# A two-layer graph transformer kernel: four weight matrices added to the sparse product's items on chip

### What does this kernel compute?

```python
# x: 1250 x 1024, 20000 edges (src, dst, edge_weight), dst ascending
def _L0_gnn_ref(x, nnz_weight, bias, edge_index):
    row, col = (edge_index[0], edge_index[1])
    W = jnp.zeros((1024, 1024)).at[row, col].add(nnz_weight)
    return x @ W.T + bias
...
xn = _layernorm(x, axis=-1)
x = x + _L0_gnn_ref(xn, edge_weight, L0_gnn_bias, edge_index) + _L0_mix_ref(xn[None], ...)[0]
x = x + _L0_ffn_ref(_layernorm(x, axis=-1)[None], L0_ffn_rhs)[0]
...   # second layer: graph convolution by edge counts, attention, mixture of experts
```

### What was edited?

The copies are stored in the layout of the product's items: the scatter index is changed from `dst * 1024 + src` to one in which item `src // 128` holds 128 rows of 1024, by six more operations of VectorE in the first stage. The three joins in DRAM are gone. An item is loaded from copy 0, and GpSimd then issues three adding transfers into `raw`, one from each of the copies 1, 2 and 3, each waiting for the one before it on the same buffer; they are done for two items side by side. For items 0 and 1 this is at the end of `out0`, for the pairs 2-3, 4-5 and 6-7 in `sparse`, ahead of the split of the pair's first item.

```diff
--- before.py
+++ after.py
@@ -130,8 +130,7 @@
         cnt_flat = dram("cnt_flat", [TT * P * NT + P, 1])
         cnt_s = cnt_flat[0:TT * P * NT, :].rearrange("(j p f) o -> j p (f o)", p=P, f=NT)
         w_flat = [dram(f"w_flat{n}", [D * D + P, 1]) for n in range(CHAINS)]
-        w_rows = [w[0:D * D, :].rearrange("(r f) o -> r (f o)", f=D) for w in w_flat]
-        wg_s = w_rows[0].rearrange("(k p) (m f) -> m p k f", p=P, f=P)
+        w_items = [w[0:D * D, :].rearrange("(m p f) o -> m p (f o)", p=P, f=D) for w in w_flat]
         key_s = dram("key_s", [ERP, 2 * EP])
         key_flat = key_s.rearrange("r e -> (r e)")
         att_s = dram("att_s", [KT, P, NT])
@@ -151,7 +150,7 @@
         w_zeroed, c_zeroed = lasting("weight_matrices_zeroed"), lasting("count_matrix_zeroed")
         keys_out, sets_in = lasting("edge_keys_stored"), [lasting(f"edge_set_in{n}") for n in range(2)]
         w_added, c_added = [lasting(f"weights_added{n}") for n in range(CHAINS)], lasting("counts_added")
-        w_joined = lasting("weight_matrices_joined")
+        w_all_added = lasting("all_weights_added")
 
         spare = {}
 
@@ -227,7 +226,8 @@
             rows_i = raw[0:ERP, 0, 0:4 * EP].bitcast(I32)
             rows_f = raw[0:ERP, 1, 0:4 * EP]
             src_i, dst_i, high_i = (raw[0:EP, 0, 512 + ET * n:512 + ET * n + ET].bitcast(I32) for n in range(3))
-            srcf, dstf, lowf, highf = (tmp[0:EP, 3, ET * n:ET * n + ET] for n in range(4))
+            src_tile_i, dst_tile_i = (raw[0:EP, 1, 512 + ET * n:512 + ET * n + ET].bitcast(I32) for n in range(2))
+            srcf, dstf, lowf, highf, src_tile, dst_tile = (tmp[0:EP, 3, ET * n:ET * n + ET] for n in range(6))
             marks_high = tmp[0:EP, 0:3, :].rearrange("p a b -> p (a b)")[:, 0:ET * NDW // 2].bitcast(BF16)\
                 .rearrange("p (t f) -> p t f", f=NDW)
             edges_in, rows_in, keyed = sem("p_edges"), sem("p_edge_rows"), sem("p_keys")
@@ -277,7 +277,13 @@
                         last.then_inc(marked, 1)
                     link(dve.scalar_tensor_tensor(ed.key, dstf, float(NT), srcf, ALU.mult, ALU.add))
                     dve.tensor_scalar(ed.c_key, ed.key, ed.c_spare, None, ALU.subtract)
+                    dve.tensor_scalar(src_tile_i, src_i, 7, None, ALU.logical_shift_right)
+                    link(dve.tensor_scalar(dst_tile_i, dst_i, 7, None, ALU.logical_shift_right))
+                    dve.tensor_copy(src_tile, src_tile_i)
+                    link(dve.tensor_copy(dst_tile, dst_tile_i))
                     dve.scalar_tensor_tensor(ed.w_key, dstf, float(D), srcf, ALU.mult, ALU.add)
+                    link(dve.tensor_tensor(src_tile, src_tile, dst_tile, ALU.subtract))
+                    link(dve.scalar_tensor_tensor(ed.w_key, src_tile, float(P * D - P), ed.w_key, ALU.mult, ALU.add))
                     link(dve.tensor_scalar(ed.inside, srcf, float(D), None, ALU.is_lt))
                     dve.tensor_scalar(ed.w_key, ed.w_key, ed.w_spare, None, ALU.subtract)
                     link(dve.scalar_tensor_tensor(ed.inside, dstf, float(D), ed.inside, ALU.is_lt, ALU.mult))
@@ -343,11 +349,7 @@
 
             def load(n, q, source, size):
                 sp.wait_ge(split, n + 1)
-                if len(source.shape) == 4:
-                    sp.dma_start(raw[:, q % 2, 0:size].rearrange("p (k f) -> p k f", f=P),
-                                 source.rearrange("a p k f -> (a p) k f")).then_inc(raw_in[q % 2], 16)
-                else:
-                    sp.dma_start(raw[:, q % 2, 0:size], source.rearrange("a p f -> (a p) f")).then_inc(raw_in[q % 2], 16)
+                sp.dma_start(raw[:, q % 2, 0:size], source.rearrange("a p f -> (a p) f")).then_inc(raw_in[q % 2], 16)
 
             ahead = carried["items"]
             if ahead:
@@ -943,7 +945,7 @@
             return spare["kept"][:, k - 4, :] if early == KT and k >= 4 else tmp[:, k % 4, :]
 
         def product(name, items, bias, k_tiles=KT, per=ITEM, parts=1, load=None, prep=None,
-                    fetch=0, fetch_from=None, sums=False, following=None, late=None, store=None, beside=None, split_here=True):
+                    fetch=0, fetch_from=None, sums=False, following=None, late=None, store=None, beside=None, split_here=True, item_parts=(), following_parts=()):
 
 
 
@@ -954,6 +956,7 @@
             ready, x_in, fetched = sem(name + "_resident"), sem(name + "_x_in"), sem(name + "_rows_fetched")
             summed, rows_out = sem(name + "_summed"), sem(name + "_rows_out")
             cast, pool_cast = sem(name + "_item_cast"), sem(name + "_item_rounded")
+            parts_in = [sem(f"{name}_item_parts{s}") for s in range(2)]
             x_pieces = [] if split_here else [sem(f"{name}_x_piece{n}") for n in range(KT)]
             kp, count = k_tiles // parts, KT * parts
             then = (following, ITEM, (count - 3 + SLOTS, count - 2 + SLOTS)) if following is not None else None
@@ -966,20 +969,53 @@
 
                 @block.gpsimd
                 def _(pool):
-                    if split_here:
+                    if split_here and not item_parts:
                         stream_split(pool, name, count, per, raw_in, split, used, lambda i, q: i * 4 + q + 1, 4,
                                      then=then, beside=None if beside is None else lambda n: beside(pool, n))
+                        return
+
+                    def complete(items, parts):
+
+                        for n in items:
+                            pool.wait_ge(raw_in[n % 2], 16 * (n // 2 + 1))
+                        for m, part in enumerate(parts):
+                            for n in items:
+                                if m:
+                                    pool.wait_ge(parts_in[n % 2], 16 * ((n // 2 - 1) * len(parts) + m))
+                                pool.dma_start(raw[:, n % 2, :], part[n % count], accum_op=ALU.add).then_inc(parts_in[n % 2], 16)
+                        for n in items:
+                            pool.wait_ge(parts_in[n % 2], 16 * (n // 2) * len(parts))
+
+                    def halve(n, free, rounded):
+                        pool.wait_ge(used, free)
+                        pool.tensor_copy(wh[:, n % SLOTS, :], raw[:, n % 2, :]).then_inc(pool_cast, 1)
+                        pool.wait_ge(pool_cast, rounded)
+                        pool.tensor_tensor(wl[:, n % SLOTS, :], raw[:, n % 2, :], wh[:, n % SLOTS, :].bitcast(F32),
+                                           ALU.subtract).then_inc(split, 1)
+
+                    pool.sem_inc(split, LEAD + 2)
+                    if split_here:
+                        for n in range(0, count, 2):
+                            for m in (n, n + 1):
+                                if n:
+                                    if m == n:
+                                        complete((n, n + 1), item_parts)
+                                    halve(m, m + 1, m - 1)
+                                beside(pool, m)
                     else:
-                        carried["next"] = 2
-                        pool.sem_inc(split, LEAD + 2)
                         beside(pool)
                         pool.wait_ge(split, count + LEAD)
-                        for q in range(2):
-                            pool.wait_ge(raw_in[q], 16 * (count // 2 + 1))
-                            pool.wait_ge(used, then[2][q])
-                            pool.tensor_copy(wh[:, q, :], raw[:, q, :]).then_inc(pool_cast, 1)
-                            pool.wait_ge(pool_cast, q + 1)
-                            pool.tensor_tensor(wl[:, q, :], raw[:, q, :], wh[:, q, :].bitcast(F32), ALU.subtract).then_inc(split, 1)
+                        for n in range(2):
+                            pool.wait_ge(raw_in[n], 16 * (count // 2 + 1))
+                        for m, part in enumerate(following_parts):
+                            for n in range(2):
+                                if m:
+                                    pool.wait_ge(parts_in[n], 16 * m)
+                                pool.dma_start(raw[:, n, :], part[n], accum_op=ALU.add).then_inc(parts_in[n], 16)
+                        for n in range(2):
+                            pool.wait_ge(parts_in[n], 16 * len(following_parts))
+                            halve(count + n, then[2][n], n + 1)
+                    carried["next"] = 0 if following is None else 2
 
                 if prep is not None or load is not None:
                     @block.scalar
@@ -2102,17 +2138,11 @@
             first = COUNTS_FROM[name]
             return lambda pool, n: held["edges"].add_counts(pool, range(first + share * n, first + share * n + share))
 
-        def join_weights(pool):
+        def last_weights(pool):
             held["edges"].add_weights(pool, range(7 * W_LKV + W_LOUT, ET))
             for c in range(CHAINS):
                 pool.wait_ge(w_added[c], 16 * ((ET + CHAINS - 1 - c) // CHAINS))
-            joined = 0
```

(11 more changed lines are left out.)

### What did one profiled run look like?

How to read it: one execution, slowest core, us unless ns; L and a number is a source line. 1 busy time by engine, 2 the same in 40 slices (tenths; PEclk the granted TensorE clock), 3 DMA queues, 4 the chain that set the end, 5 groups by cost and what they waited for, 6 DMA issues and landing times. The chain is left out here.

```text
span 2750.6 us, 34042 instructions
## 1 busy us (share of the span) xinstructions
PE 2245.0 (82%) x12813; PEld 2023.8 (74%) x12813; DVE 1082.2 (39%) x1427; ACT 537.0 (20%) x878; POOL 1278.1 (46%) x727
## 2 busy tenths in 40 slices
PE   5799989685395364899988888988599985699997
PEld 4799978485394353899966666766399985698897
DVE  5777757520226784311144444344611213111111
ACT  1322223310101012100033333233300002122221
POOL 2488778330362046666588888865122300121111
PEclk7799999898696585999997979799799985799999
DMA  7355466788510011442367767654341228487963
GB/s 279 149 119 119 98 169 138 108 115 156 115 24 16 16 31 39 133 96 39 109 217 228 220 208 225 206 160 148 117 155 44 101 94 332 155 277 260 326 212 54
DMA packets 257164, 399.45 MB, mean 145 GB/s; under 512 B 145175, under 2 KB 177710, under 8 KB 250162
## 3 DMA queue, kind: packets, MB, share of 16 engines
q1 hardware_dynamic: 76626, 251.84, 26.3%
q0 software_dynamic: 148176, 58.56, 14.3%
q10 hardware_dynamic: 32272, 87.87, 10.4%
HBM read 247.96 MB, written 162.13 MB: 149 GB/s over the span
## 5 line engine op out<-in xcount | busy, mean ns | idle before, releaser
L75 PE MATMUL ps<-rh,wh 128*128 128x418 f32 x1344 | 493.1, 367 | 137.3 <-DVE rl L1126 110.7
L76 PE MATMUL ps<-rl,wh 128*128 128x418 f32 x1344 | 479.4, 357 | 0.0
L77 PE MATMUL ps<-rh,wl 128*128 128x418 f32 x1344 | 478.6, 356 | 0.0
L218 POOL DMA_INDIRECT cnt_flat<-edge_counts x160 | 326.3, 2040 | 229.6 <-DMA cnt_flat<-edge_counts 167.1
L210 POOL DMA_INDIRECT w_flat<-edge_weights x160 | 334.2, 2089 | 191.1 <-DMA w_flat<-edge_weights 97.2
L75 PE MATMUL ps<-wh,rh 128*128 128x256 f32 x1280 | 364.4, 285 | 32.5 <-POOL rl L553 20.8
L75 PEld LDWEIGHTS ps<-rh,wh 128*128 128x128 f32 x1344 | 258.4, 192 | 151.1 <-issue 114.8
L76 PE MATMUL ps<-wl,rh 128*128 128x256 f32 x1280 | 363.2, 284 | 0.0
L77 PE MATMUL ps<-wh,rl 128*128 128x256 f32 x1280 | 363.0, 284 | 0.0
L75 PEld LDWEIGHTS ps<-wh,rh 128*128 128x128 f32 x1280 | 244.2, 191 | 33.7 <-issue 21.2
L76 PEld LDWEIGHTS ps<-rl,wh 128*128 128x128 f32 x1344 | 259.4, 193 | 8.7 <-issue 5.3
(11 more groups left out here) (304 smaller groups left out, 3632.0 us busy)
## 6 DMA issues: line engine op xcount, KB each, us to landing
raw<-moe SPq DMA_DIRECT2D x64, 512.0 KB, 5.2
moe_hi<-wh SPq DMA_DIRECT2D x64, 512.0 KB, 2.6
moe_lo<-wl SPq DMA_DIRECT2D x64, 512.0 KB, 4.1
expert_high<-moe_hi SPq DMA_DIRECT2D x16, 1376.0 KB, 16.0
expert_low<-moe_lo SPq DMA_DIRECT2D x16, 1376.0 KB, 20.0
w_flat<-wl POOLq DMA_DIRECT2D x4, 4096.0 KB, 39.3
w_flat<-w_flat POOLq DMA_DIRECT2D x3, 4096.0 KB, 23.6
expert_high<-moe_hi SPq DMA_DIRECT2D x8, 1536.0 KB, 25.3
```

What stands on the lines that cost most here:

```text
L75: pe.matmul(out, lh, rh, start=first, stop=False)
L76: pe.matmul(out, lh, rl, start=False, stop=False)
L77: return pe.matmul(out, ll, rh, start=False, stop=last)
L218: pool.indirect_dma_start(out=cnt_flat[:, :], out_offset=bass.IndirectOffsetOnAxis(ap=self.c_index[:, t:t + 1], axis=0), in_=self.count[:, ...
```

### How fast was the old version?

| what | value |
|---|---|
| median of 3 runs | 2744.46 us (2733.55 to 2745.54) |
| profiled execution: its own time, its span | 2752.42 us, 2750.6 us |
| busy: TensorE, VectorE, ScalarE, GpSimd | 82%, 39%, 20%, 46% |
| TensorE idle ahead of `sparse` (L75 waits for the first low half of the activations) | 75.0 us |
| mean granted TensorE clock over the span | 0.872 |
| join of two copies, 4096 KB each, issue to landing, median | 23.6 us |
| load of one item of W, 512 KB, issue to landing, median | 4.8 us |
| count scatter-add, issue to landing, median | 4.2 us |

### Did it help?

About level: a run takes 0.46% less time than it did.

The changed kernel takes 2732.69 us, the median of 20 runs (2721.74 to 2746.78), against 2745.53 us of 20 runs of the kernel before: ratio 0.9954, 95% interval 0.9933 to 0.9975, some 12.8 us or 0.46% less. On another chip the pair gave 2711.41 against 2733.15 us, ratio 0.9926 (0.989 to 0.9962). The profiled execution took 2741.66 us with a span of 2739.9 us. The change is a small gain, where no change was forecast.

A forecast was written before the change was run, and what follows sets the result against it. The start and end of the sparse product were taken to bound the kernel's end: 45 us earlier start and 45 us later end cancel, lost clock adds about 3 us, giving 2748 us, no change, range 2723 to 2776.

The forecast's parts named there:

- two shifts: Sparse product: starts some 45 us earlier without the joins, and its last item ends 45 us later against its start.
- the length of the product: Sparse product: last item ends about 158 us after the start instead of 113.
- The joins: Ahead of the sparse product: removing the three joins takes 67 us away.
- The rounds ahead of the product: First two items: three rounds of adding transfers, 7.3 us a round, 22 us in all.
- The pair inside the product: GpSimd in the sparse product: waits 22 us of rounds per pair without scattering, 43 to 44 us against TensorE's 27.
- The first pair: GpSimd at the product's start: 16.5 us for its first four count scatters, then rounds; item 2 comes about 11 us late.
- The sum: Sparse product: items 2, 4 and 6 about 11, 14 and 15 us late, last item ending 45 us later.
- The lost clock: Sparse product: some clock lost after each new gap adds about 3 us.
- The limit: Sparse product: TensorE's 13.4 us an item was the limit; GpSimd, not scattering during rounds, now needs 43 to 44 us a pair.
- The index arithmetic: First stage: the added operations fall into VectorE's wait and cost nothing.

The follow-up runs named there:

- The second pair: Kernel before and changed kernel, both unaltered, traced once more on one chip: changed 2711.41 us, ratio 0.9926; the kernel before 2720.12 us in its one run.

### Why was the prediction wrong?

The prediction was that two shifts cancel: a start of the product 45 us earlier, a product 45 us longer, and 3 us of lost clock, 2748 us. The mechanism was right and the sizes were not. Counted from the landing of the last scatter, the product started 47.9 us sooner and took 37.1 us longer, where 45 and 48 were forecast: a gain of 10.8 us in the first pair of traces. The second pair shows 9.5; the times show 12.8 us (ratio 0.9954, interval 0.9933 to 0.9975). The step that failed is the length of the product, which was put 11 us too high.

- The joins. The prediction took them as wholly on the path, 67 us. With them left out of the kernel before, the time fell by 66 us (ratio 0.9758). Right.
- The rounds ahead of the product (a round is one adding transfer for each of two items, side by side). They were put at 7.3 us each, 22 us; they took 5.6 each, 16.9. Part of that went back, as the load of the two items took 6.4 us (664.19 to 670.59) instead of 4.3. This term was 3 us too large.
- The pair inside the product. GpSimd was to need "43 to 44 us a pair" of items: three rounds, then two splits and four count scatters. This is the step that failed most: it took 40.1 and 41.3 us. The rounds were sized well here (20.9, 22.1 and 21.0 against 22). The 21 to 22 us for two splits and four scatters were too much: they took 19.2. Of this 0.8 us is the first cast of a pair, which has no scatter in front of it and takes 1.04 us; the casts at 1.83 to 1.86 us, from which the price was taken, start while a scatter is still being issued. The row used as the price, 11.1 us an item, was also one of the dearer ones: the next two items took 10.2 and 10.1.
- The first pair. Four scatters, three rounds and a split were priced at 42.7 us in sum and took 39.6: 15.3 instead of 16.5, 20.9 instead of 22, 3.5 instead of 4.2.
- The sum. The gaps named, 11, 14 and 15 us, add up to 40 and not to 45; 43 to 44 us a pair against 27 of TensorE give 16 to 17 for the second and third, and only with these does the 45 come out. The gaps were 8.1, 12.1 and 10.7. TensorE started item 6 119.1 us after the start of the product, where the forecast's 158 less its last 27 gives 131. Of these 12 us the two pair times make 5.6 and the first pair 3.1; the rest stands in none of the terms that the prediction named.
- The lost clock. It was put at 3 us. TensorE was busy for 117.8 us in the product instead of 111.7, at a mean granted clock of 0.87 instead of 0.98; after each gap an item takes 15.9 to 16.2 us, from its first matmul to its eviction, instead of 13.7. But the next pair came late by GpSimd's pace anyway, so of these 6 us the first two gaps' share only shortened the following gap. What lengthens the product is the share after the last gap: 29.9 us from the first matmul of item 6 to the last eviction, where the last two items took 27.2 before, from eviction to eviction. So 3 us was about right. This is worked out from the rows; no run separates it.
- The limit. That the rounds hurt because GpSimd does rounds, splits and scatters in turn is shown: without the 16 count scatters the product takes 115.8 us instead of 149 and the whole 25 to 32 us less, with rounds of unchanged length.
- The index arithmetic was taken as free. The first scatter starts at 135.57 us before the change and at 135.59 after it, and with the layout alone the time did not change (ratio 1.0006, 0.9971 to 1.0042). The last scatter did land later on average with the new layout (649.0 to 664.2 us in five traces against 645.3 to 650.3 in four); what delays it, and whether the layout does, stays open.
- The layout was given no part in the sum, and it has one. With the adding transfers in the old layout, so in pieces of 512 bytes instead of 4 KB, the twelve rounds take 10.2 us more, the lead 39.1 and the product 157.1 us: 196.2 in sum, where the kernel before has 195.1 and the changed one 184.3. The whole kernel's ratio was then 0.9987 (0.9955 to 1.0019). By the one trace of it the exchange of joins for rounds is worth nothing in the old layout, and the shorter rounds of the new one are the gain; the times do not contradict this but do not prove it either, since the interval overlaps with that of the changed kernel.

The main cause of the measured 12.8 us: 67 us of joins ahead of the product became 17 us of rounds there, so that the product starts 48 us sooner after the last scatter, and nine more rounds inside the product cost 37 us, since they stand in GpSimd's one line of work. With those nine rounds left out the kernel took 2683.14 us against 2731.63 before (ratio 0.9802), and the product 112 us again. The interval of the times, 0.9933 to 0.9975, is 7 to 18 us and holds the 9.5 and 10.8 us of the traces; on the second chip it is 10 to 30 us (0.989 to 0.9962), so there the times show somewhat more than the trace's 9.5. Where the product starts and ends in a single trace does not show the gain: in the first pair the last scatter landed 14 us later after the change and the product ended 3.1 us later, with a later part 14 us shorter; in the second pair the product ended 10.6 us earlier, with a later part 7.4 us longer.

The rounds must follow one another: an accumulate reads its destination and writes it later, and another transfer's write that lands in between is lost, as the Trainium skill says in "DMA: Bandwidth & Descriptors", section "Rules for kernel authors". No run here tried two at once on one buffer; what the trace shows is the price, 5.6 us a round.

The same page of the Trainium skill gives, in "Anatomy of one DMA — SWDGE (gpsimd) path", a fit for transfers that GpSimd issues, 2.0 us plus the bytes over 436 GB/s, about 3.2 us for 512 KB, an estimate from that page. The adding transfers, two side by side, landed in 5.5 us (median of 24), so here the measurement decides.

### What carries over to other kernels?

When a sum over copies moves from a bulk pass into the items' own loads, price it twice: once as what it takes from the front, and once as what it adds to each item on the engine that issues it, which here went from 21 to 40 us a pair against the consumer's 27. Take the price of a step from a row in which it stands as it will stand after the change, alone or behind a scatter. Where two large terms nearly cancel, half a per cent of the kernel is decided by a microsecond per round, so the width of the pieces deserves a term of its own.

### What did the runs show of the hardware?

- An adding transfer of 512 KB from DRAM onto the chip, two of them side by side, landed in 5.5 us (median) in pieces of 4 KB and in 6.5 us in pieces of 512 bytes; a plain load of the same item took 4.4. GpSimd was held 0.86 us for issuing one of the former and 1.55 us for the latter:

```profile
raw<-w_flat POOLq DMA_DIRECT2D x24, 512.0 KB, 5.5
raw<-w_flat SPq DMA_DIRECT2D x8, 512.0 KB, 4.4
```

```profile
raw<-w_flat POOLq DMA_DIRECT2D x24, 512.0 KB, 6.5
```

The first fence is the changed kernel's table of DMA issues between 600 and 860 us, the second that of the kernel with the old layout.

- A gap of 8.1 us was enough for TensorE's clock to fall. The mean granted clock of the gap's stretch was 0.63, and the first matmul after it took 0.71 us, twice the 0.35 of those before it, which is the lower of the clock's two levels (1.2 GHz). TensorE had been busy for 29.4 us before it stopped:

```profile
728.69 0.35 PE L77 MATMUL ps<-rh,wl 128*128 128x418 f32 x1
737.15 0.71 PE L75 MATMUL ps<-rh,wh 128*128 128x418 f32 x1 [8.11 <-POOL wl L993]
```
